# Four cross-attention layers on one core: a one-slot filling with row-wise softmax for the first slot, and earlier maxima for slot 5

## The chip, the cores and the metric

The kernel runs on one core of a Trainium2 chip. The metric is the device time of one execution in microseconds; lower is better. The engines are TensorE (PE, matmuls, into PSUM banks of 128 x 512 fp32), VectorE (DVE), ScalarE (ACT), GpSimd (POOL), and SyncE (SP), which issues most DMAs. ACT issues DMAs too.

## The reference, cut to what matters

Four cross-attention layers run in turn on x of shape (4, 256, 160), with a context of shape (4, 256, 256), 20 heads of width 8. A layer's keys and values come from the context, and different stretches of the context (text, image and other tokens) use different weights and have softmaxes of their own. In outline, for one batch element:

```python
q = heads(x @ W_q)                             # 20 heads of 8
text, ip = ctx[:-4], ctx[-4:]                  # layer 0: 252 text keys, 4 image keys
k, v = heads(text @ W_k), heads(text @ W_v)
p = softmax(q @ k.T / sqrt(8))                 # (20, 256, 252)
out = p @ v
# layer 0 adds an attention over the 4 image keys, whose scores also contain a
# cosine of (p @ text) with the image keys, weighted by a spatial mask
x = x + merge(out) @ W_out + b_out
```

Layer 1 has 77 text keys and 179 image keys, and its scores are steered by a map that is made from an attention over the text. Layers 2 and 3 are plain, with two and four softmaxes.

## The kernel before

A slot is one layer of one batch element: slot s is layer s // 4 of batch s % 4, 16 slots in all. A slot is worked off in 20 steps, one per head. All engines walk through the same steps (s, h) in a hand-written order; what is done beside the heads stands in tables. Slots below 0 are the filling, which has no heads of its own: it begins at FIRST = -3, so there are three such slots.

**Scores.** Keys K and queries Q of a slot are projected in fp32 (matmuls at L848 and L827) and split into three bf16 parts: ACT's high part (L1028), DVE's remainder `rest` (L1412), ACT's middle part, POOL's low part (L1585). SP stores the parts to DRAM and loads them back as stacks of 48 rows, `kstack` and `qstack`, from which one bf16 matmul gives scores of fp32 quality. This happens for slot s + 3 while slot s runs.

**Maxima.** The softmax needs the row maximum of each query. First the scores are made with queries on partitions (L725, two heads per unit, `score_for_max`), and DVE takes the maxima per segment (L1275; for layer 1 also the custom operation at L1290; for layer 0 it copies the image scores, L1279). A unit (a, j, u) is slot a, quad j of four heads, u one of two query halves and two heads. The maxima of a slot are split into three bf16 parts too (`split_maxima`), turned by TensorE (hop M, L908), sent through DRAM (`maxima_to_stack`), and become further rows of the stack. Then the scores are made again with keys on partitions, with the maxima subtracted in the same matmul (L741, `score_for_exp`), and ACT takes the exponential of 512 elements per head into `probs` (L1048). `FIRST_QUADS` and `score_units` say in which steps units are made; from slot 1 on slot s makes the quads s * 5 + 8 and the four after it, counted over all slots, so it works 8 quads ahead.

**Values.** In layer 0 (slots 0 to 3) `text_product` multiplies the probabilities of head h - 4 in step h with the whole text (L819): four matmuls with 269 columns in two PSUM banks of the three in TEXT_BANKS. ACT squares each result (L1081), DVE copies 13 columns out (L1313), and that frees the bank. In the later layers `values_product` works on quads (L796, L789).

**Hops.** Everything else goes over PSUM banks 5 and 6, which are called hops: K, Q, V (values), M, OUT, AT, WT, VIP and VW (image values of layer 0, L935 and L945), NORM, FULL, PT, SEM, SEMT (the steering of layer 1). `PLACES` gives the step of each hop by regime. In slots 0 to 3 there is only bank 5. The K, Q, V and OUT hops are long ones: their first half stands at the end of the step before. The remainder of a K or Q made in the last step of slot 3 is taken in slot 4.

```python
def hop_banks(s):
    return [5] if 0 <= s < B else [5, 6]
def score_banks(s):
    return [2, 3, 4] if s < 0 else [2, 3] if s < B else [2, 3, 7]
...
            pe.wait_ge(warm_zeroed, 1)
            for _ in range(3):
                mm(bank[0][:], probs[:, 0, 0, 0:P], probs[:, 0].rearrange("p c q -> p (c q)"), start=True, stop=True)
```

In the filling K and Q of slots 0, 1 and 2 are made one per slot of the filling, quads 0 to 3 of the maxima, V of slot 0, NORM and the first VIP. Slot 0 starts with its first `score_for_exp`, for which the turned maxima of quads 0 and 1 must be back from DRAM.

## Time and profile before

| what | us |
|---|---|
| time, median of 3 runs (lowest, highest) | 640.25 (639.57, 642.29) |
| profiled execution: its own time | 643.69 |
| its span, from the first to the last instruction | 641.9 |
| TensorE busy | 557.0 (87%) |
| VectorE busy | 390.3 (61%) |
| ScalarE busy | 385.7 (60%) |
| GpSimd busy | 153.4 (24%) |

The rows below come from that profiled execution. Busy shares are means over stages with different limits; the page's 40 slices are 16 us each. A row of a timeline that says "x4" is a group of four instructions, and its time reaches to the modelled end of the last, so that neighbouring groups overlap a little. A row that says "x16" for an fp32 matmul counts two instructions for each matmul of the code. In brackets stands how long the engine was idle before the group and who released it. The granted clock is a share of 2.4 GHz: 1.00 is that level, 0.50 is 1.2 GHz.

### The profile page before, as it was taken

To read this page: it belongs to the slowest core of one execution; us is meant where nothing else is said; L and a number is where in the kernel's file an instruction comes from. 1 tells how busy PE (TensorE), PEld (TensorE's weight loads), DVE (VectorE), ACT (ScalarE), POOL (GpSimd) and SP (SyncE) were. 2 spreads that over 40 slices of the span, in tenths; PEclk is the share of its full clock that TensorE was granted. 3 is DMA by queue.
4 is the path that set the end of the run, shared out by engine and by line. 5 is a ranking of instruction groups with operands and counts; after the bars stand their busy time and mean duration, and the time that the engine had idled before them with its cause. 6 is when DMAs were issued, how large, how long until landed. Compare 5 with 4: busy or idle time off the path is not lost.

```text
span 641.9 us, 12259 instructions
## 1 busy us (share of the span) xinstructions
PE 557.0 (87%) x4084; PEld 363.5 (57%) x4084; DVE 390.3 (61%) x1588; ACT 385.7 (60%) x963; POOL 153.4 (24%) x259
## 2 busy tenths in 40 slices
PE   8277999989999999997787978888899899888884
PEld 4134776767777777774454545455565565554442
DVE  1365556544455455428765899987867878768121
ACT  2123556676577567655845677786756665656661
POOL 6101100200110010004334475751411211112021
PEclk9555899999999999997776789899988999999997
DMA  4967410440171031003114041423533425310100
GB/s 136 239 113 178 114 56 23 122 98 8 32 200 51 3 86 42 9 16 85 29 39 92 10 119 34 105 65 77 131 71 71 110 71 106 77 29 0 28 11 10
DMA packets 61201, 46.45 MB, mean 72 GB/s; under 512 B 4281, under 2 KB 59641, under 8 KB 61141
## 3 DMA queue, kind: packets, MB, share of 16 engines
q1 hardware_dynamic: 58469, 43.62, 28.7%
q10 hardware_dynamic: 2672, 2.05, 1.3%
q8 instruction: 34, 0.56, 0.4%
q14 instruction: 26, 0.21, 0.1%
HBM read 28.05 MB, written 17.61 MB: 71 GB/s over the span
## 4 chain that ended last, share of the span: by engine, by line
PE 62%; DVE 19%; ACT 9%; issue 4%; DMA 3%; POOL 2%; SPq 0%; DVEq 0%; POOLq 0%; ACTq 0%
PE bank L819 21%; PE bank L827 8%; DVE negmax L1275 8%; PE bank L741 6%; PE bank L848 5%; PE bank L789 5%; PE bank L883 4%; PE bank L725 4%; ACT probs L1048 4%; PE bank L796 3%; DVE bank L1302 2%; DVE bank L1290 2%; DMA qstack<-q_dram 2%; DVE rest L1412 2%; PE bank L919 1%
## 5 line engine op out<-in xcount | busy, mean ns | idle before, releaser
L1275 DVE TENSOR_REDUCE negmax<-bank 128x2 f32<-128x154 f32 (+5 forms) x640 | 202.2, 369 | 19.2 <-PE bank L725 18.3
L1048 ACT ACTIVATE probs<-bank 128x512 f32<-128x512 f32 x280 | 153.8, 596 | 50.8 <-PE bank L741 34.5
L819 PE MATMUL bank<-early_late,probs 128*128 128x269 f32 x640 | 164.4, 402 | 3.8 <-DVE parts_out L1313 3.6
L819 PEld LDWEIGHTS bank<-early_late,probs 128*128 128x128 f32 x640 | 117.8, 191 | 36.2 <-issue 9.5
L1081 ACT ACTIVATE bank<-bank 128x256 f32<-128x256 f32 x160 | 59.4, 371 | 65.0 <-PE bank L819 63.8
L741 PE MATMUL bank<-qstack,kstack 54*128 54x256 bf16 (+1 forms) x640 | 66.1, 285 | 32.8 <-ACT probs L1048 13.0
L725 PE MATMUL bank<-kstack,qstack 48*128 48x256 bf16 x640 | 68.3, 291 | 16.0 <-DMA qstack<-q_dram 10.0
L1313 DVE COPY parts_out<-bank 128x13 f32<-128x13 f32 x160 | 26.0, 169 | 70.6 <-ACT bank L1081 70.0
L741 PEld LDWEIGHTS bank<-qstack,kstack 54*128 54x128 bf16 (+1 forms) x640 | 20.0, 95 | 85.5 <-ACT probs L1048 44.6
L1598 POOL TENSOR_TENSOR steered<-steered,semk 128x512 f32<-128x512 f32 x40 | 51.2, 1281 | 57.9 <-ACT steered L1028 57.9
L1576 POOL TENSOR_TENSOR early_late<-vals_wide,colscale 128x26 f32<-128x26 f32 x80 | 17.1, 236 | 174.2 <-PE bank L819 173.2
L1290 DVE CUSTOM_DVE_ANT_0 bank<-bank,semq 128x179 f32<-128x179 f32 x160 | 51.4, 362 | 0.0
L796 PE MATMUL bank<-probs,vals_mid 128*32 128x256 f32 x640 | 49.0, 429 | 0.0
L725 PEld LDWEIGHTS bank<-kstack,qstack 48*128 48x128 bf16 x640 | 33.4, 100 | 24.4 <-issue 14.0
L848 PE MATMUL bank<-ctxT,wk 128*80 128x77 f32 (+4 forms) x320 | 45.4, 289 | 1.8 <-DVE rest L1412 1.2
L1028 ACT ACTIVATE early_late<-bank 128x256 f32<-128x256 f32 (+1 forms) x60 | 27.4, 457 | 30.6 <-PE bank L789 17.8
L848 PEld LDWEIGHTS bank<-ctxT,wk 128*80 128x80 f32 x320 | 35.9, 166 | 11.9 <-issue 6.6
L827 PE MATMUL bank<-attnT,wo 80*80 80x256 f32 x128 | 36.5, 417 | 1.7 <-ACT wT L1028 0.7
L1302 DVE TENSOR_TENSOR bank<-bank,semk 128x512 f32<-128x512 f32 x40 | 27.8, 695 | 16.7 <-PE bank L741 16.5
L1585 POOL TENSOR_TENSOR ksplit<-rest,ksplit 80x512 bf16<-80x512 f32 x16 | 18.5, 1157 | 80.8 <-ACT ksplit L1028 80.8
L1417 DVE SCALAR_TENSOR_TENSOR xT<-bank,bo,xT 80x256 f32<-80x256 f32 x32 | 13.9, 475 | 38.5 <-PE bank L827 27.3
L827 PE MATMUL bank<-xT,wq 80*80 80x256 f32 x128 | 34.0, 405 | 2.5 <-DVE xT L1417 1.2
(117 smaller groups left out, 708.9 us busy)
## 6 DMA issues: line engine op xcount, KB each, us to landing
kstack<-k_dram SPq DMA_DIRECT2D x32, 240.0 KB
qstack<-q_dram SPq DMA_DIRECT2D x32, 240.0 KB, 4.7
k_dram<-ksplit SPq DMA_DIRECT2D x16, 240.0 KB, 3.7
q_dram<-qsplit SPq DMA_DIRECT2D x16, 240.0 KB, 2.3
k_dram<-ksplit SPq DMA_DIRECT2D x16, 160.0 KB, 2.9
q_dram<-qsplit SPq DMA_DIRECT2D x16, 160.0 KB, 2.0
early_late<-in_text SPq DMA_DIRECT2D x4, 512.0 KB
early_late<-in_text SPq DMA_DIRECT2D x4, 496.0 KB
```

The costliest lines, as they stand in the source:

```text
L725: return mm(out[:, i * T:(i + 1) * T], qstack[r0:r0 + ROWS, batch(a), 2 * j + i, qt * P:(qt + 1) * P], kstack[r0:r0 + ROWS, batch(a), 2 * ...
L741: return mm(bank[plan.st[s * H + h][0]][:, c * S:(c + 1) * S], kstack[r0:r0 + rows, batch(s), h // 2, c * P:(c + 1) * P], qstack[r0:r0 + r ...
L796: ins = mm(bank[4][i * rows:(i + 1) * rows, 0:S], buf[:, s % 2, part, h, :], probs[:, (s * H + h) % 8, part, :], start=(part == 0), stop=( ...
L819: ins = mm(out[:, 0:E + COLS], probs[:, n % 8, c, qt * P:(qt + 1) * P], text[:, batch(s) % 2, n % RING, c, 0:E + COLS], start=(c == 0), st ...
L827: ins = mm(out[0:HALF, half * cols:(half + 1) * cols], w[:, k, half * HALF:(half + 1) * HALF], src[:, k, :], start=(k == 0), stop=(k == 1 ...
L848: ins = mm(out[0:HALF, part * T + a:part * T + z], wk[l][:, g, e, part * HALF:(part + 1) * HALF], ctxT[:, e, b * T + a:b * T + z], start=( ...
L1048: nc.scalar.activation(probs[:, n % 8].rearrange("p c q -> p (c q)"), source, ACT.Exp, scale=SCALE).then_inc(probs_ready, 1)
L1081: nc.scalar.activation(y, y, ACT.Square, accum_out=norm2[:, s % 2, qt, h:h + 1]).then_inc(y_squared, 1)
L1275: return nc.vector.tensor_reduce(dst[:, :, g:z], src[:, :, lo:hi].rearrange("p s (g k) -> p s g k", g=z - g), AX.X, ALU.max, negate=True)
L1290: ins = nc.vector.tensor_tensor_reduce(out=x, in0=x, in1=semq[:, a % 2, qt * T + lo:(qt + 1) * T], scale=-1.0, scalar=3.0e38, op0=ALU.add, ...
L1302: tt(scores, scores, semk[:, s % 3], ALU.add).then_inc(st_steered[0], 1)
L1598: tt(scores, scores, semk[:, s % 3], ALU.add).then_inc(st_steered[1], 1)
```

## The change

The filling has one slot (FIRST = -1). In it only K and Q of slot 0 are made, with NORM and V. K and Q of slots 1 to 3 are made in slot 0, and so are both VIP.

Slot 0 no longer makes its scores twice. The scores with queries on partitions are the only ones: DVE takes the maxima (`row_maxima`, negated, and scaled into a bias), ACT takes exponentials of the 252 text keys with that bias, query by query, into `rows` (`exponentials_by_row`, two operations per unit), and TensorE turns them in blocks of 128 x 128 fp32 (`rows_turned`, eight transposes per pair of heads) into the banks from which ACT then copies `probs`. The first two quads (DIRECT = 2, eight units) don't go through the stacks at all: `score_direct` is one fp32 matmul of 80 rows by 512 columns with whole queries `qfull` and keys `kmask`, which DVE has masked by head (`mask_keys`, 80 x 1024 elements for each quad). The other three quads of slot 0 use the stacks, in slot 0 itself. Slot 0 has no maxima to turn and store; slot 1 has its in two groups.

The units move: 8 in the filling (16 before), 28 in slot 0 (36), 36 in slot 1 (20), 20 in slot 2 (20), 28 in slot 3 (20), 12 in slot 4 (20). Slot 3 now makes all that slot 5 needs, and slot 4 has none in its first eight steps. The query remainder of the last step of slot 3 is taken by DVE in slot 3's tail, among its last text copies.

ACT issues all its loads ahead of its first operation: image keys, query weights, x of batch 0, the head mask, six constants, two weights of values, and context and x of batches 1 to 3. SP sends the text of batch 0 (1 MB with its copies) ahead of slot 0's parts. NORM is first of all hops, with one of three warming matmuls behind it. Of the three big zero fills on POOL, that of `vals_mid` stands at step 12 of slot 0, as `kmask` lies in the same memory. `rows` shares memory with the tiles of layer 1's steering.

```diff
-FIRST_QUADS = {-2: [[], [], [0], [1], [2]], -1: [[3], [], [], [], []], 0: [[4, 5], [6, 7], [8, 9], [10], [11, 12]]}
...
+DIRECT = 2
+def quad_units(a, j, order=(0, 1, 2, 3)):
+    return [(a, j, u) for u in order]
+def first_units():
+    own = [quad_units(0, j) for j in range(QUADS)]
+    second = [unit for j in range(QUADS) for unit in quad_units(1, j, (1, 0, 3, 2))]
+    third = [unit for j in range(QUADS) for unit in quad_units(2, j)]
+    fourth = [unit for j in range(3) for unit in quad_units(3, j)]
+    table = {-1: {h: [] for h in range(H)}, 0: {h: [] for h in range(H)}, 1: {h: [] for h in range(H)}}
+    for j in range(DIRECT):
+        table[-1][4 + 4 * j] = own[j][:2]
+        table[-1][5 + 4 * j] = own[j][2:]
+    for j in range(DIRECT, QUADS):
+        for step, units in enumerate((own[j][:1], own[j][1:2], own[j][2:])):
+            table[0][4 * j - 4 + step] = units
+    for h, count in ((8, 1), (9, 1), (11, 2), (12, 1), (13, 1), (15, 2), (16, 2), (17, 2), (18, 2), (19, 2)):
+        table[0][h] = table[0][h] + [second.pop(0) for _ in range(count)]
+    for h in range(2):
+        table[1][h] = [second.pop(0) for _ in range(2)]
+    for h in range(2, 12):
+        table[1][h] = [third.pop(0) for _ in range(2)]
+    for h in (12, 13, 14, 16, 17, 18):
+        table[1][h] = [fourth.pop(0) for _ in range(2)]
+    return table
+FIRST_UNITS = first_units()
+LATER_QUADS = {3: [[23], [24], [25, 26], [27, 28], [29]], 4: [[], [], [30], [31], [32]]}
...
-    return [(0, 2), (2, QUADS)] if a == 0 else [(0, QUADS)]
+    return [] if a == 0 else [(0, 2), (2, QUADS)] if a == 1 else [(0, QUADS)]
...
-    "filling": dict(K=[1], Q=[3], V=[13], M=[16]),
-    "before": dict(K=[1], Q=[5], NORM=[7], VIP=[7]),
-    "first": dict(K=[2], VW=[6, 10], VIP=[8], V=[11], M=[4, 13], Q=[18]),
+    "filling": dict(K=[1], Q=[3], NORM=[0], V=[7]),
+    "first": dict(K=[1, 6, 15], Q=[3, 9, 18], VIP=[8, 11], VW=[10, 14], V=[12], M=[17]),
+    "second": dict(FULL=[0], PT=[4], K=[2], LATE=[3, 5], SEM=[6], SEMT=[8], V=[11], M=[4, 14], AT=[9], WT=[15], OUT=[17],
+                   EARLY=[16, 19], Q=[19]),
...
-SPLIT_FIRST = {-2: [(15, 0, 0)], -1: [], 0: [(3, 0, 1), (11, 1, 0)]}
+SPLIT_FIRST = {-1: [], 0: [(16, 1, 0)], 1: [(3, 1, 1), (12, 2, 0)]}
...
-        keys["K"] = [("K", ahead)]
-        keys["Q"] = [("Q", ahead)]
+    made = [0] if s < 0 else [1, 2, 3] if s == 0 else [ahead] if ahead is not None else []
+    keys["K"] = [("K", x) for x in made]
+    keys["Q"] = [("Q", x) for x in made]
...
-FIRST, LAST = -3, SLOTS
+IMAGE["second"] = IMAGE["text"]
+FIRST, LAST = -1, SLOTS
...
-    return [2, 3, 4] if s < 0 else [2, 3] if s < B else [2, 3, 7]
+    return [2, 3, 4, 7] if s < 0 else [2, 3] if s < B else [2, 3, 7]
...
+        kmask = vals_mid[0:HALF].rearrange("p i c h k -> p (i c h k)")[:, 0:DIRECT * 4 * T]\
+            .rearrange("p (j e x) -> p j e x", j=DIRECT, e=2)
+        headmask = sb("headmask", [HALF, NS])
...
+            sp.wait_ge(text_zeroed, 1)
+            load_text(0)
+            first_to_stack()
+            load(wo[:], "wo", loaded_wo)
+            keys_to_stack(1)
+            queries_to_stack(1)
+            sp.dma_start(wq[:, 1:NL], t["wq"][:, 1:NL]).then_inc(loaded_wq[1], 16)
+            load_later(0)
+            load_text(1)
+            keys_to_stack(2)
+            queries_to_stack(2)
+            maxima_to_stack(1, 0)
+            keys_to_stack(3)
+            queries_to_stack(3)
+            for s in range(1, LAST):
                 load_later(s)
...
+                if a == 0 and j < DIRECT and u == 0:
+                    pe.wait_ge(direct_ready, 1)
+                    if j == 0:
+                        pe.wait_ge(keys_masked, 1)
+                    else:
+                        taken(pe, ("K", 0))
                 if last is not None:
-                    pe.wait_ge(s_free, last + 1)
-                elif b == 7:
+                    pe.wait_ge(s_free, plan.unit[last][0] + 1)
+                    if last[0] == 0:
...
+                        pe.wait_ge(rows_ready, row_units(last[1], last[2]))
...
+            def score_direct(j, u):
+                qt, half = heads_of(u)
+                return mm(bank[plan.unit[(0, j, u)][1]][:], qfull[:, half, qt * P:(qt + 1) * P], kmask[:, j, half],
+                          start=True, stop=True)
...
+            def rows_turned(h):
+                if h == 0:
+                    pe.wait_ge(loaded_const, 16 * CONSTANTS)
+                pe.wait_ge(rows_ready, row_units(h // 4, 3))
+                for i in range(2):
+                    last = plan.st[h + i][1]
+                    if last is not None:
+                        scores_left(pe, last)
+                    out = bank[plan.st[h + i][0]]
+                    for c in range(KT):
+                        for qt in range(QT):
+                            ins = nc.tensor.transpose(out[:, c * S + qt * P:c * S + (qt + 1) * P],
+                                                      rows[:, h // 4 % 2, qt, h % 4 + i, c * P:(c + 1) * P], ident[:])
+                    ins.then_inc(st_full, 1)
...
+            warm(2)
...
+                    if (s, h) == (FIRST, 0):
+                        warm(1)
...
+            act.dma_start(ip_keys[:], t["image_keys"]).then_inc(loaded_ip, 16)
             act.dma_start(wq[:, 0], t["wq"][:, 0]).then_inc(loaded_wq[0], 16)
             load_x(act, 0)
-            load_ctx(act, 1)
-            load_x(act, 1)
+            act.dma_start(headmask[:], t["headmask"]).then_inc(loaded_mask, 16)
+            for name, dst in (("segmask", segmask), ("ident", ident), ("identb", identb),
+                              ("spatial", spatial), ("bo", bo), ("ipmask", ipmask)):
+                act.dma_start(dst[:], t[name]).then_inc(loaded_const, 16)
+            act.dma_start(wv_keys[:], t["wv_keys"]).then_inc(loaded_w[0], 16)
+            act.dma_start(wvip[:], t["wvip"]).then_inc(loaded_w[0], 16)
+            for b in range(1, B):
+                load_ctx(act, b)
+                load_x(act, b)
...
+                if s == 0:
+                    copy(dst, source).then_inc(probs_ready, 1)
+                    return
+                nc.scalar.activation(dst, source, ACT.Exp, scale=SCALE).then_inc(probs_ready, 1)
+            def exponentials_by_row(j, u):
+                qt, half = heads_of(u)
+                source = bank[plan.unit[(0, j, u)][1]]
+                act.wait_ge(rowmax_ready, row_units(j, u))
+                if j >= 2:
+                    act.wait_ge(st_full, st_count(0, 4 * (j - 2) + 3))
+                text_keys = SEGS[0][0][1]
+                for i in range(2):
+                    h = half + 2 * i
+                    ins = nc.scalar.activation(rows[:, j % 2, qt, h, 0:text_keys], source[:, i * T:i * T + text_keys],
+                                               ACT.Exp, bias=row_bias(qt, 4 * j + h), scale=SCALE)
+                ins.then_inc(rows_ready, 1)
...
                     nc.scalar.activation(ipn[:, 1], ipn[:, 0], ACT.Sqrt).then_inc(root_ready, 1)
+                    act.wait_ge(ones_ready, 1)
+                    nc.scalar.activation(fused[:, 2, 0, 0, 0:1], ones[:, 0:1], ACT.Exp)
                 elif kind in ("K", "Q"):
                     act.wait_ge(hop_full, n + 1)
+                    if key == ("K", 0):
+                        act.wait_ge(keys_masked, 1)
+                    if key == ("Q", 0):
+                        copy(qfull[:].rearrange("p h q -> p (h q)"), src[0:HALF]).then_inc(direct_ready, 1)
...
+                if key == ("K", 0):
+                    act.wait_ge(keys_rest, 1)
+                else:
+                    taken(act, key)
                 copy(parts[:, 1], rest[:]).then_inc(rest_ready, 1)
...
+                    for a, *unit in score_units(s, h):
+                        if a == 0:
+                            if unit == [0, 0]:
+                                act.wait_ge(rows_zeroed, 1)
+                            exponentials_by_row(*unit)
...
+            def row_maxima(j, u):
+                qt, half = heads_of(u)
+                n, b, _ = plan.unit[(0, j, u)]
+                dve.wait_ge(s_full, n + 1)
+                src = bank[b][:].rearrange("p (s t) -> p s t", s=2)
+                h0 = 4 * j + half
+                raw = negmax[:, 0, qt, h0:h0 + 3:2]
+                mark(nc.vector.tensor_reduce(raw, src[:, :, 0:SEGS[0][0][1]], AX.X, ALU.max, negate=True), "row")
+                nc.vector.tensor_copy(s_ip[:, 0, qt].rearrange("p (s e) n -> p s e n", e=2)[:, 2 * j:2 * j + 2, half, :],
+                                      src[:, :, T - NIP0:T]).then_inc(s_free, 1)
+                marked("row")
+                ts(negmax[:, 0, qt, 2 * H + h0:2 * H + h0 + 3:2], raw, SCALE, None, ALU.mult).then_inc(rowmax_ready, 1)
+            def mask_keys(j, src):
+                k = src[0:HALF].rearrange("p (e t) -> p e t", e=2).unsqueeze(2).broadcast_to([HALF, 2, 2, T])
+                heads = headmask[:, 2 * j:2 * j + 2].unsqueeze(1).unsqueeze(3).broadcast_to([HALF, 2, 2, T])
+                return tt(kmask[:, j].rearrange("p e (s t) -> p e s t", s=2), k, heads, ALU.mult)
             def maxima(a, j, u):
+                if a == 0:
+                    row_maxima(j, u)
+                    return
...
+                        mask_keys(0, src).then_inc(keys_masked, 1)
...
-                    tt(left, src[0:HALF].rearrange("p (h t) -> p h t", h=2), parts[:, 0], ALU.subtract).then_inc(hop_taken[hb], 1)
+                    ins = tt(left, src[0:HALF].rearrange("p (h t) -> p h t", h=2), parts[:, 0], ALU.subtract)
+                    if key == ("K", 0):
+                        ins.then_inc(keys_rest, 1)
+                        ins = mask_keys(1, src)
+                    ins.then_inc(hop_taken[hb], 1)
...
+                    if s * H + h != B * H:
+                        for key in parts_at(s * H + h):
+                            hop(key)
...
+                        if h == H - 4:
+                            for key in parts_at(B * H):
+                                hop(key)
...
+                    if (s, h) == (0, 12):
+                        pool.wait_ge(s_full, 4 * DIRECT)
+                        nc.gpsimd.memset(vals_mid[:], 0.0).then_inc(vals_zeroed, 1)
```

## Rows read from the trace of the kernel before

**Rows 1.** Page, part 2: TensorE's granted clock in 40 equal slices of the span.
```profile
PEclk9555899999999999997776789899988999999997
```

**Rows 2.** Chain that ended last, 0 to 70 us: start us, us, what.
```profile
1.21 6.30 DMA ctxT<-in_ctxT
...
18.39 7.62 DMA qstack<-q_dram
```

**Rows 3.** Busy us (and instructions) of each engine by stage, then clock, DMA share, GB/s.
```profile
26.00:52.30 26.30, 19.11 (x80) 11.45 (x82) 16.14 (x67) 6.75 (x12) 3.09 (x6) 0.50 0.79 182
52.30:64.50 12.20, 8.72 (x49) 4.93 (x48) 7.78 (x29) 3.11 (x6) 0.05 (x1) 0.50 0.69 146
64.50:111.10 46.60, 46.08 (x254) 33.57 (x252) 27.60 (x122) 25.99 (x88) 4.25 (x15) 0.96 0.25 64
111.10:165.30 54.20, 52.35 (x295) 39.48 (x294) 27.41 (x125) 36.01 (x117) 6.89 (x24) 1.00 0.28 69
...
222.70:289.00 66.30, 64.06 (x353) 49.06 (x354) 30.51 (x176) 43.55 (x142) 6.66 (x22) 1.00 0.16 37
289.00:333.00 44.00, 33.50 (x230) 19.31 (x232) 32.62 (x143) 27.21 (x56) 16.09 (x14) 0.75 0.21 50
```

**Rows 4.** Timeline of TensorE's matmuls: start us, us, what, [idle before, releaser].
```profile
1.45 5.49 PE L983 MATMUL bank<-probs 128*128 128x512 f32 x6 [1.45 <-DVE probs L1477]
7.56 2.43 PE L848 MATMUL bank<-ctxT,wk 128*80 128x252 f32 x16 [0.62 <-DMA ctxT<-in_ctxT]
...
14.25 1.93 PE L827 MATMUL bank<-xT,wq 80*80 80x256 f32 x8 [0.26 <-DVE rest L1412]
...
63.53 0.61 PE L741 MATMUL bank<-qstack,kstack 54*128 54x256 bf16 x4 [1.74 <-DVE negmax L1275]
...
64.50 3.95 PE L819 MATMUL bank<-early_late,probs 128*128 128x269 f32 x8
...
70.83 0.39 PE L741 MATMUL bank<-qstack,kstack 54*128 54x256 bf16 x4
71.06 0.38 PE L725 MATMUL bank<-kstack,qstack 48*128 48x256 bf16 x4
71.37 2.08 PE L819 MATMUL bank<-early_late,probs 128*128 128x269 f32 x8
...
79.27 1.25 PE L935 MATMUL bank<-ip_keys,wvip 128*80 128x160 f32 x8
...
151.91 0.38 PE L951 MATMUL bank<-ident,fused 128*80 128x128 f32 x2
```

**Rows 5.** Timeline of ScalarE (ACT) and its DMA issues (ACTq), 0 to 75 us.
```profile
1.91 0.61 ACTq L556 DMA_DIRECT2D ctxT<-in_ctxT  x1
...
10.03 0.59 ACT L1028 ACTIVATE ksplit<-bank 80x512 bf16<-80x512 f32 x1 [5.53 <-PE bank L848]
...
15.02 0.45 ACTq L1197 DMA_DIRECT2D identb<-in_identb  x1
...
49.37 1.28 ACT L1098 ACT_TABLE_LOAD   x1
50.66 0.22 ACT L1098 ACTIVATE ipn<-ipn 128x16 f32<-128x16 f32 x1
```

**Rows 6.** Timeline of VectorE (DVE), filling and slot 4.
```profile
10.73 0.69 DVE L1412 TENSOR_TENSOR rest<-bank,ksplit 80x512 f32<-80x512 f32 x1 [9.33 <-ACT ksplit L1028]
...
26.85 0.74 DVE L1275 TENSOR_REDUCE negmax<-bank 128x2 f32<-128x504 f32 x2
...
290.03 0.31 DVE L1275 TENSOR_REDUCE negmax<-bank 128x2 f32<-128x154 f32 x1
...
290.82 0.32 DVE L1275 TENSOR_REDUCE negmax<-bank 128x2 f32<-128x154 f32 x1
```

**Rows 7.** Busy time in the single us from 17 to 18, columns as in rows 3.
```profile
17.00:18.00 1.00, 0.00 (x0) 0.00 (x0) 0.00 (x0) 0.00 (x0) 0.00 (x0) 0.56 0.62 125
```

**Rows 8.** Timeline of TensorE's matmuls, slot 4.
```profile
297.60 0.61 PE L741 MATMUL bank<-qstack,kstack 54*128 54x256 bf16 x4 [2.69 <-DVE negmax L1290]
```

179 lines of the change are left out of this document (88 added, 91 removed).

## The prediction

> **What bounds the kernel now.** I read the page first, then the chain of work that ended last over the first 70 us, then busy time by stage, then the engines' timelines around the edit. The page's clock row [rows 1] has TensorE at half level in slices 1 to 3 (16 to 64 us), then at 0.8 to 0.9, and at 0.6 to 0.8 from 288 to 368 us. In those two stretches TensorE isn't the bound, and the change edits just their surroundings. In the chain [rows 2] the reader is to see two DMA waits early, 6.30 us for the context and 7.62 us for query rows that come back from DRAM. By stage [rows 3] the filling (0 to 52.3 us) has little TensorE work for its length, the first four heads of slot 0 (52.3 to 64.5) run at clock 0.50, and from 64.5 to 289 TensorE is busy for nearly all of each stage: 46.08 of 46.60, 52.35 of 54.20, 64.06 of 66.30. That stretch is TensorE's sum of work. Whatever is added there costs its full time; whatever is hidden in DVE or ACT costs nothing. From 289 to 333 (slot 4) TensorE is busy for 33.50 of 44.00 at clock 0.75 and DVE for 32.62: a chain of short waits through DVE sets the pace.
>
> **Part 1, the filling of one slot in place of three: when does the first text product start?** Before, it starts at 64.50 [rows 4].
>
> TensorE: two warming matmuls, NORM, one more. Six instructions (three matmuls) took 5.49 [rows 4], so 1.83 each; with NORM this ends near 8.0, no earlier than the context lands. K of batch 0 takes 2.4 and Q 1.93 [rows 4]: 12.3.
>
> ACT: all its 18 DMA issues now stand ahead of its first operation. At 0.45 for a constant and 0.61 for a context [rows 5], about 9.6 us from 0.74: 10.3. Then NORM's Sqrt with its table (1.28 and 0.22), then the table of Exp and one element (1.28, 0.2) [rows 5]: 13.3. DVE waits in its queue for the root (11.8), needs 0.4 for the reciprocal and the scale, and only then masks the keys. The mask is 80x1024 elements, twice the 80x512 of 0.69 [rows 6], so 1.2 to 1.3: 13.5. ACT's high copy of K (0.59 [rows 5]) to 14.1, DVE's rest to 14.8, ACT's middle copy to 15.4, the whole queries to 16.0. So the direct scores begin near 16.0, as against 26.0 (18.39 + 7.62 [rows 2]) for the first scores before. The added wait in ACT's queue (issues and tables) is 3.3 us here; if the tables overlapped nothing it could be 4, if the issues were cheaper 1.
>
> The Trainium skill ("ScalarE: Activation LUTs", What ACT_TABLE_LOAD costs) adds about 1.38 us of drain to each table switch; by it the direct scores would start 2.8 us later. In this trace the root follows its 1.28 us load at once [rows 5], so the trace disagrees, and I take the trace.
>
> Direct scores: 8 matmuls of 80x512 in fp32. No row has that shape; the nearest is the warming 128x512, 1.83 at half clock. TensorE has been idle for 3.7 us by then. The clock was at 0.56 in the us from 17 [rows 7], after work had ended at 16.2 [rows 4], so they start at half level. It rose between the text product at 64.50 (3.95 for eight instructions) and the one at 71.37 (2.08), after work that knows no gap from 63.53 on [rows 4]; so I let it rise 4.5 us in. Two and a half matmuls at 1.83, five and a half at half of that, and the values hop between them (1.35): 16.0 + 4.6 + 5.0 + 1.35 = 27. DVE needs one reduce of 504 elements and two small operations for each, 0.9 to 1.0 [rows 6], and ACT two exponentials of 252 keys (a copy of 512 elements takes 0.59 [rows 5], so 0.3 to 0.5), so neither passes TensorE. If the clock stays low the eight cost 14.6 and the values 2.7: 33.
>
> Slot 0's first steps: three groups of eight transposes, K of batch 1, Q of batch 1, one unit. Two transposes take 0.38 [rows 4], of which some is a tail that the next matmul overlaps (four scores take 0.39, yet the next group starts after 0.23): 0.11 to 0.19 each. I take 0.16: 3 x 1.28 + 2.4 + 1.93 + 0.15 = 8.3. First text product: **35.0**, bounds 33 and 43. Gained up to here: 64.5 - 35.0 = 29.5.
>
> **Part 2, what the saturated stretch pays back.** At full clock, from there to the end of slot 3:
> - transposes instead of the bf16 scores of slot 0, 7 pairs of heads: (1.28 - 0.23) x 7 = 7.4 (0.23 is from the pair's scores to the next units [rows 4]; at 0.11 for a transpose it is 4.6, at 0.19 9.0);
> - K of batches 2 and 3, which were made before this stretch: 2 x 2.37 [rows 4] = 4.7; Q of batch 2: 1.9; image values of the first two batches (L935): 1.25;
> - 16 units of maxima now in slot 1 that stood in the filling: 0.31 for two [rows 4], 2.5; slot 3's 8 more: 1.2; half a pair in slot 0: 0.15;
> - one transposed group of maxima leaves slot 0 and one comes to slot 1: nothing.
> Sum 19.1. The first text product no longer runs at half clock (3.95 against 2.08 [rows 4]): -1.9. **+17.2**.
>
> Stalls. In slots 0 to 3 the hops share one PSUM bank, and a long hop is begun at the end of the step before. A hop in step h followed by a long one in h+1 makes TensorE wait for the evacuation; there was one such place in slot 0 and it is the 0.52 of 46.60 - 46.08 [rows 3]. Now there are four or five (VIP at 8 and Q at 9, VIP at 11 and V at 12, VW at 14 and K at 15, M at 17 and Q at 18): +2.4. ACT in slot 0 gains 12 units of row exponentials (0.6 to 1.0 each) and two more batches' parts. Per pair of heads I count 5.3 of ACT against 7.3 of TensorE, so it isn't the bound, but it holds the squares that free three text banks: +2, bounds 0 and 7. DVE gains 16 x 0.74 = 12 us in slot 1, where it was busy 27.41 of 54.20, and 8 x 0.79 in slot 3, where it was busy 30.51 of 66.30 [rows 3, 6]: in steps of two units it needs 1.8 of TensorE's 2.35, so it is covered except beside the image stages: +1.1, bounds 0 and 4. If that cover were gone, all 12 would count. Together **+5.5**, bounds 2 and 14.
>
> The DMAs: SP sends the 1 MB of text ahead of slot 0's own rows, and these are needed for quad 2 (step 4 of slot 0, about 34.8). The last part of Q is made near 19, stored by 22; rows came 7.62 after their issue [rows 2], so they land at 30. Covered by 4 to 5 us. Later stores on SP stand behind maxima_to_stack(1, 0), but the rows they bring are used half a slot or more later. The changed order also puts 640 KB of layer 1's weights there; needed a slot later: nothing.
>
> The masks of the keys are read from vals_mid, whose zero fill moves to POOL at step 12: POOL was busy 4.25 of 46.60 there [rows 3]: nothing.
>
> **Part 3, slot 4.** The third pair's scores waited 2.69 for DVE's minimum of the units (L1290), and the clock fell to 0.50 in it [rows 8]. A unit of layer 1 takes DVE 0.79, from its reduce at 290.03 to the next unit's [rows 6]; eight leave the first eight heads: 6.3 us of DVE work. Q's remainder (0.69) goes ahead of them, so K's product of slot 7 need no longer wait for it (1.2 us in that stage). What is left in these heads is about 13 of ACT and two chains through table loads, so not all of it is gained. Lower bound 0 if those chains end last anyway, upper 8 if the clock also stays up. I take **-4.5**, nearer the middle.
>
> **Sum.** -29.5 + 17.2 + 5.5 - 4.5 = -11.3. The profiled execution took 643.69: 632.4. The median shown is 640.25, 3.44 less; in its terms **629**. Slots 5 to 15 only shift.
>
> **Rivals.**
> - *Clock (slower).* The rows are turned by 80 transposes in slot 0. If these keep TensorE at 1.2 GHz, each us of the roughly 58 us of work between the first text product and slot 1 costs another; from about 11 us on (a fifth of the slot) the change loses, and with the whole slot at half level it ends near 687, with a third of it near 648. Against it: the pair at 151.91 stood in a stretch of clock 1.00 [rows 3, 4], though with text products round it, as here too; transposes are 1.28 of each pair's 7.3. The Trainium skill speaks for it ("TensorE: Matmul & The Clock Gate", Part 4: PE-mode transpose): transposes don't count as busy for the clock. No stretch here is mostly transposes, so the trace doesn't settle it. Chance 0.07.
> - *DMA.* Text, weights and contexts crowd the first 25 us, and slot 0's rows come 5 to 8 us later than needed. For it: rows took 7.62 with another slot's stores beside them [rows 2], and now 1 MB of text stands just ahead in their own queue and three contexts in ACT's. Against it: those are asked for before 11 us, and the rows only at 22. Then about 635. Chance 0.13.
> - *Queues.* In slots 0 and 1 ACT's and DVE's order hold back text banks more than I allow, 8 us or more in all. It is then 637 to 642, no change to be seen. Chance 0.10.
> - *More.* The stalls stay near 2, slot 4's clock stays up: 621. Chance 0.13.
> - *Forecast*, 0.57, its own range 624 to 634.
>
> **How the numbers follow.** A half per cent, 3.2 us, is about what can be told from no change. Faster by that (below 637): forecast, more, DMA nearly whole, a little of queues: 0.83. Same: the rest of queues and DMA: 0.09. Slower: the clock and the worst of queues: 0.08. The range that leaves out 2 in 10 reaches from half of "more" to most of "queues": 618 to 639.
>
> **What would show it.** Direct scores starting near 16 and the first at 1.8; slot 0's first transposes near 27; the first text product near 35; the rest of slot 0 longer by about 18 (46.6 before); slot 1 starting near 99 instead of 111, slot 4 near 282 instead of 289; slot 4 of 39 to 40. TensorE idle in slots 0 to 3 near 11. It is wrong if slot 0's clock is under 0.9 after 35, if TensorE waits for kstack or qstack at step 4 or 8, or if its idle before a text product is more than 5 us in slot 0.

## The result, and the profile after

The changed kernel takes **649.88 us** (median of 4 runs, 646.78 to 653.53); the kernel before took 640.6 (4 runs, 639.57 to 642.29) beside it. The ratio of after to before is 1.014 with a 95% interval of 1.010 to 1.018: slower, where 629 and faster was forecast. Ratios, here and below, leave out executions over 1.5% slower than the fastest of the same kernel; medians and ranges keep them. The profiled execution of after took 647.49, with a span of 645.6; that of before 643.69 and 641.9.

The first part of the change did what was asked of it. Timeline of TensorE after, from the filling to the first text product (columns as in [rows 4]):

```profile
9.16 1.93 PE L925 MATMUL bank<-xT,wq 80*80 80x256 f32 x8
18.49 7.20 PE L793 MATMUL bank<-vals_mid,qfull 80*128 80x512 f32 x8 [7.39 <-ACT qfull L1138]
25.48 1.99 PE L981 MATMUL bank<-wv_keys,ctxT 128*128 128x176 f32 x8
27.30 3.60 PE L793 MATMUL bank<-vals_mid,qfull 80*128 80x512 f32 x8
30.73 1.04 PE L816 MATMUL bank<-ident,shared 128*128 128x128 f32 x8
...
38.53 1.85 PE L917 MATMUL bank<-early_late,probs 128*128 128x269 f32 x7
```

The direct scores start at 18.49. The first four (eight instructions, since each fp32 matmul is recorded twice) take 7.20, the second four 3.60: they cross the change of clock. The first text product starts at 38.53, where it was 64.50 in [rows 4]: 26.0 us earlier. Where these went is seen by stage (columns as in [rows 3]; the stages are slot 0 from its first text product, slot 1, slot 3, slot 4):

```profile
38.50:109.40 70.90, 60.94 (x329) 44.88 (x328) 31.18 (x125) 37.50 (x117) 9.85 (x19) 0.95 0.37 91
109.40:168.90 59.50, 56.93 (x329) 40.10 (x328) 40.19 (x181) 36.76 (x118) 7.21 (x24) 1.00 0.31 72
...
226.30:293.90 67.60, 66.20 (x369) 49.37 (x370) 37.08 (x216) 43.17 (x140) 6.69 (x22) 1.00 0.15 37
293.90:338.60 44.70, 33.66 (x215) 18.84 (x214) 27.88 (x103) 27.09 (x58) 15.81 (x14) 0.72 0.19 49
338.60:375.20 36.60, 30.02 (x248) 17.83 (x246) 27.23 (x126) 24.01 (x52) 18.55 (x20) 0.83 0.25 58
```

Against [rows 3]: the rest of slot 0 took 46.6 and takes 70.9 (+24.3); slot 1 took 54.2 and takes 59.5 (+5.3); slot 3 starts 3.6 later than before and takes 67.6 against 66.3 (+1.3); slot 4 takes 44.7 against 44.0 (+0.7). Slot 5, not in [rows 3], took 38.95 before at a clock of 0.72 (the row below) and takes 36.6 at 0.83. The end comes 3.7 later in the span. TensorE isn't busy for 9.96 us of slot 0, where it was 0.52 before.

```profile
333.00:371.95 38.95, 33.83 (x244) 18.89 (x244) 27.93 (x126) 24.30 (x53) 18.27 (x20) 0.72 0.24 54
```

What TensorE waited for in slot 0 after (38.5 to 109.4: us in total, times, longest):

```profile
PE bank L799 <- ACT shared L1175: 5.1, 4, 2.0
PE bank L925 <- ACT maxT L1138: 1.2, 1, 1.2
PE bank L799 <- DMA qstack<-q_dram: 1.0, 1, 1.0
PE bank L925 <- DVE vbT L1559: 0.7, 1, 0.7
```

L1175 is the new exponential by query. TensorE may put new scores into a bank only when ACT has read the old ones from it, and there are two such banks in slot 0 (`score_banks`), so a unit of rows that is late on ACT stops TensorE two units on. One of the four waits cost more than its length (TensorE's timeline and ACT's, then single us with the granted clock as third value from the end):

```profile
66.62 0.43 ACT L1138 ACTIVATE vw<-bank 80x320 f32<-80x320 f32 x1 [1.24 <-PE bank L1042]
66.96 1.53 ACT L1175 ACTIVATE shared<-bank,negmax 128x252 f32<-128x252 f32 x4
```

```profile
68.59 0.61 PE L799 MATMUL bank<-kstack,qstack 48*128 48x256 bf16 x4 [2.00 <-ACT shared L1175]
69.13 3.96 PE L917 MATMUL bank<-early_late,probs 128*128 128x269 f32 x8
72.88 2.07 PE L1032 MATMUL bank<-ip_keys,wvip 128*80 128x160 f32 x8
...
82.22 0.39 PE L799 MATMUL bank<-kstack,qstack 48*128 48x256 bf16 x4 [2.02 <-ACT shared L1175]
```

```profile
66.00:67.00 1.00, 0.58 (x5) 0.30 (x3) 0.00 (x0) 0.38 (x2) 0.00 (x0) 1.00 0.95 170
67.00:68.00 1.00, 0.00 (x0) 0.00 (x0) 0.00 (x0) 1.00 (x4) 0.00 (x0) 0.85 1.27 202
68.00:69.00 1.00, 0.41 (x4) 0.16 (x4) 0.00 (x0) 0.49 (x2) 0.00 (x0) 0.50 0.48 141
...
74.00:75.00 1.00, 0.95 (x5) 0.65 (x3) 0.01 (x1) 0.11 (x1) 1.00 (x1) 0.73 0.02 5
```

Four row exponentials stood behind ACT's copy of VW, for which ACT itself had waited 1.24 us; TensorE idled for 2.00 us, and the clock fell to 0.50 at 67.7 and came back at 74.5. The text product behind it took 3.96 instead of 2.08 [rows 4], the image values 2.07 instead of 1.25 [rows 4]: another 2.7 us. The last of the four waits, 2.02 us before 82.22, has the same releaser and nearly the same length, and no fall came with it (the clock is 1.00 from 81 to 92). So a fall of the clock behind such a wait isn't certain.

### The profile page after: what moved, and what is told of

It reads as the page before. It is cut to its first block, busy times and chain, and to the rows that moved or that the text cites. A ratio compares the mean times of both kernels' runs of the same rounds, so it can differ in the third digit from the quotient of the medians.

```text
span 645.6 us, 12389 instructions
## 1 busy us (share of the span) xinstructions
PE 561.2 (87%) x4122; PEld 367.4 (57%) x4122; DVE 394.1 (61%) x1583; ACT 399.2 (62%) x1003; POOL 153.9 (24%) x260
## 3 DMA queue, kind: packets, MB, share of 16 engines
q10 hardware_dynamic: 2912, 2.07, 1.5%
## 4 chain that ended last, share of the span: by engine, by line
PE 58%; DVE 20%; ACT 11%; issue 5%; POOL 2%; DMA 2%; ACTq 2%; SPq 0%; DVEq 0%; POOLq 0%
PE bank L917 19%; PE bank L925 8%; DVE negmax L1431 8%; PE bank L831 5%; PE bank L886 4%; ACT probs L1162 4%; PE bank L981 4%; PE bank L799 4%; PE bank L946 3%; PE bank L893 2%; DVE bank L1458 2%; DVE bank L1446 2%; PE bank L793 2%; DVE rest L1572 2%; DMA qstack<-q_dram 1%
## 5 line engine op out<-in xcount | busy, mean ns | idle before, releaser
L1431 DVE TENSOR_REDUCE negmax<-bank 128x2 f32<-128x154 f32 (+3 forms) x600 | 187.4, 366 | 19.9 <-PE bank L799 19.0
L1162 ACT ACTIVATE probs<-bank 128x512 f32<-128x512 f32 x260 | 143.0, 596 | 46.4 <-PE bank L831 27.1
L917 PE MATMUL bank<-early_late,probs 128*128 128x269 f32 x640 | 167.3, 404 | 2.5 <-DVE parts_out L1469 2.2
L917 PEld LDWEIGHTS bank<-early_late,probs 128*128 128x128 f32 x640 | 116.6, 191 | 36.6 <-issue 11.4
L831 PE MATMUL bank<-qstack,kstack 54*128 54x256 bf16 (+1 forms) x600 | 60.6, 279 | 34.1 <-ACT probs L1162 18.3
L799 PE MATMUL bank<-kstack,qstack 48*128 48x256 bf16 x624 | 63.3, 277 | 6.5 <-ACT shared L1175 5.1
L1764 POOL TENSOR_TENSOR shared<-shared 128x512 f32<-128x512 f32 x40 | 51.2, 1283 | 55.8 <-ACT shared L1138 55.8
L1446 DVE CUSTOM_DVE_ANT_0 bank<-bank,shared 128x179 f32<-128x179 f32 x160 | 51.4, 362 | 0.0
L946 PE MATMUL bank<-ctxT,wk 128*80 128x77 f32 (+4 forms) x320 | 40.9, 273 | 0.6 <-ACT vw L1138 0.6
L799 PEld LDWEIGHTS bank<-kstack,qstack 48*128 48x128 bf16 x624 | 31.0, 97 | 15.9 <-issue 10.7
L1458 DVE TENSOR_TENSOR bank<-bank,shared 128x512 f32<-128x512 f32 x40 | 27.8, 695 | 16.7 <-PE bank L831 16.7
L1581 DVE SCALAR_TENSOR_TENSOR xT<-bank,bo,xT 80x256 f32<-80x256 f32 x32 | 13.9, 475 | 36.7 <-PE bank L925 27.5
L886 PE MATMUL bank<-probs,vals_wide 128*64 128x256 f32 (+1 forms) x320 | 33.1, 391 | 0.8 <-ACT early_late L1138 0.8
```

What stands on the lines that cost most here:

```text
L799: return mm(out[:, i * T:(i + 1) * T], qstack[r0:r0 + ROWS, batch(a), 2 * j + i, qt * P:(qt + 1) * P], kstack[r0:r0 + ROWS, batch(a), 2 * ...
L831: return mm(bank[plan.st[s * H + h][0]][:, c * S:(c + 1) * S], kstack[r0:r0 + rows, batch(s), h // 2, c * P:(c + 1) * P], qstack[r0:r0 + r ...
L886: ins = mm(bank[4][r:r + wide, shifted * S:(shifted + 1) * S], columns[:, k:k + wide], probs[:, (s * H + h) % 8, part, :], start=(part == ...
L917: ins = mm(out[:, 0:E + COLS], probs[:, n % 8, c, qt * P:(qt + 1) * P], text[:, batch(s) % 2, n % RING, c, 0:E + COLS], start=(c == 0), st ...
L946: ins = mm(out[0:HALF, part * T + a:part * T + z], wk[l][:, g, e, part * HALF:(part + 1) * HALF], ctxT[:, e, b * T + a:b * T + z], start=( ...
L1162: nc.scalar.activation(dst, source, ACT.Exp, scale=SCALE).then_inc(probs_ready, 1)
```

## The experiments

Each was timed in five rounds against the kernel before on its chip (medians of before: 640.99 for the first four, 641.7 for the next four, 640.78 for the last three).

**1. The part at slots 3 and 4 alone.** The kernel before with that part of the diff (slot 3 makes eight more units, Q's remainder moves into slot 3's tail):

```diff
+LATER_QUADS = {3: [[23], [24], [25, 26], [27, 28], [29]], 4: [[], [], [30], [31], [32]]}
...
-    quads = FIRST_QUADS[s][j] if s in FIRST_QUADS else ...
+    quads = LATER_QUADS[s][j] if s in LATER_QUADS else FIRST_QUADS[s][j] if s in FIRST_QUADS else ...
...
+                    if s * H + h != B * H:
+                        for key in parts_at(s * H + h):
+                            hop(key)
...
+                        if h == H - 4:
+                            for key in parts_at(B * H):
+                                hop(key)
```

> The kernel before with the last part of the change alone: slot 3 makes all maxima of slot 5, slot 4 makes none in its first eight steps, and the query remainder is taken in slot 3's tail. Theory of the prediction (VectorE's 6.3 us of maxima set the pace of slot 4): slot 4 shorter by 4 to 5 us, slot 3 longer by 1 to 2, time 637 to 638. My theory now (the trace of the changed kernel shows in slot 4 a 128x40 product of VectorE at 2.17 us where it took 0.13 before, beside GpSimd's steering, and waits for ScalarE's probabilities): slot 4 gains nothing, slot 3 loses 1 to 2, time 641 to 643.

Measured: 640.45 (638.44 to 648.78, and one execution of 2756.1), ratio 0.9999 (0.9977 to 1.0022). Its profile has slot 3 at 67.6 (+1.3), slot 4 at 42.5 (-1.5) and slot 5 at 36.7 (-2.3, clock 0.83 against 0.72). So in one trace it gains 2.5 us, and in time nothing that can be told.

**2. The other part alone.** The changed kernel with that part undone:

```diff
-LATER_QUADS = {3: [[23], [24], [25, 26], [27, 28], [29]], 4: [[], [], [30], [31], [32]]}
+LATER_QUADS = {}
...
```

> The changed kernel with that last part undone. If the tail part gains what was predicted, this is 3 us slower than the changed kernel (about 653); if it costs 1 to 2 us or nothing, this is 645 to 650 and the loss against the kernel before is all in the filling and slots 0 and 1.

Measured: 651.32 (647.77 to 652.33), ratio 1.0142 (1.0119 to 1.0165): the whole loss is in the first part. Slot 0 has the same 5.1 us of waits on the rows, two of them of 2.00 and 2.02, but here none let the clock fall: the rest of slot 0 takes 68.3 at a clock of 1.00, 2.6 less than in after.

```profile
38.60:106.90 68.30, 58.09 (x329) 42.91 (x328) 31.18 (x125) 37.50 (x117) 9.85 (x19) 1.00 0.39 94
```

That prices the fall, and it also answers the clock rival: all 80 transposes were in this kernel, 56 of them in a stretch at full clock. Slot 4 took 48.8 here, against 44.0 in before with the same instructions (clock 0.71 against 0.75). So two profiled executions can differ in slot 4 by more than the 4.5 us that were forecast for it, and what one pair of profiles shows of slot 4 is weak evidence.

**3. The row exponentials ahead of the squares and copies, in slot 0.** The same instructions in another order in ACT's queue:

```diff
+                    if s == 0:
+                        for a, *unit in score_units(s, h):
+                            if a == 0:
+                                exponentials_by_row(*unit)
                     done = behind(s, h)
...
-                    for a, *unit in score_units(s, h):
+                    for a, *unit in score_units(s, h) if s < 0 else []:
```

> The changed kernel, with ScalarE's row exponentials of slot 0 moved ahead of the squares and hops of the same step instead of behind them. Theory A (in slot 0 TensorE waits for score banks that the row exponentials free too late, 5.1 us in four waits, and the clock falls to half level after one of them): the waits go, slot 0 runs at clock 1.00 from 35 us on, slot 0 shorter by 5 to 9 us, time 641 to 644. Theory B (the transposes don't count as work for the clock): the clock falls in slot 0 all the same, gain under 3 us. Theory C (ScalarE is the bound of slot 0): the order changes nothing.

Measured: **641.6** (639.08 to 644.43), ratio 1.0018 (0.9999 to 1.0037). One edit of order gives back nearly all of the 1.1 to 1.4% that the change lost. TensorE's waits in slot 0 (38.4 to 103.3) and that stage:

```profile
PE bank L799 <- DMA qstack<-q_dram: 2.1, 1, 2.1
PE bank L925 <- ACT maxT L1138: 1.2, 1, 1.2
PE bank L946 <- ACT vw L1138: 0.7, 1, 0.7
...
```

```profile
38.40:103.30 64.90, 59.18 (x329) 44.07 (x328) 31.37 (x125) 37.31 (x117) 9.83 (x19) 0.97 0.41 98
```

The waits on L1175 are gone, and slot 0 is 6.0 shorter: 5.1 of waits and the 2.6 or 2.7 that the clock had cost, less 1.1 that TensorE now waits longer for the query rows and what came with this wait of 2.1, a clock at half from 54.2 to 57.6. So slot 0 didn't run at full clock throughout, as theory A had it. Experiment 9 has the same order, a wait of 2.08 in this place and no fall; there the rest of slot 0 takes 63.2.

**4. ACT's 14 later loads issued by SP, behind the text.** In after ACT issues 18 DMAs before its first operation, the last ending at 12.72:

```diff
...
-                act.dma_start(dst[:], t[name]).then_inc(loaded_const, 16)
-            act.dma_start(wv_keys[:], t["wv_keys"]).then_inc(loaded_w[0], 16)
-            act.dma_start(wvip[:], t["wvip"]).then_inc(loaded_w[0], 16)
...
             load_text(0)
+                sp.dma_start(dst[:], t[name]).then_inc(loaded_const, 16)
+            sp.dma_start(wv_keys[:], t["wv_keys"]).then_inc(loaded_w[0], 16)
+            sp.dma_start(wvip[:], t["wvip"]).then_inc(loaded_w[0], 16)
...
             first_to_stack()
```

> The changed kernel, with the fourteen loads behind the head mask (six constants, two weights, contexts and x of batches 1 to 3) issued by SyncE after the text instead of by ScalarE ahead of its first operation. Theory (ScalarE's queue of issues, until 12.75 us, is what sets the start of the direct scores at 18.5): the direct scores start near 13, the first text product near 33 instead of 38.5, time 4 to 6 us less than the changed kernel. Rival (the DMAs themselves, or the key mask and the parts, set it): start moves by under 2 us.

Measured: 646.01 (639.04 to 651.91), ratio 1.0032 (0.9997 to 1.0067), about 1% below the change's 1.014. The direct scores start at 12.50, 6.0 earlier, and yet the first text product starts at 38.35 in the profiled execution:

```profile
12.50 7.19 PE L801 MATMUL bank<-vals_mid,qfull 80*128 80x512 f32 x8 [2.14 <-ACT qfull L1138]
19.77 2.71 PE L989 MATMUL bank<-wv_keys,ctxT 128*128 128x176 f32 x8
22.28 7.04 PE L801 MATMUL bank<-vals_mid,qfull 80*128 80x512 f32 x8
29.10 1.91 PE L824 MATMUL bank<-ident,shared 128*128 128x128 f32 x8
```

Both halves of the scores and the first transposes ran at half level; the clock was at 1.00 in the us from 10, at 0.50 in that from 12, and back only at 32. The executions say that this isn't always so: three at a mean clock of 0.948 or 0.949 took 639.0 to 640.5, two at 0.924 and 0.926 took 647.4 and 646.2. The edit moves the start; in the profiled execution the later return of the clock took nearly all of that back before the first text product.

**5. The changed kernel again**, as the ground for its companions.

> The changed kernel again, nothing altered. It gives the ground for its companions on the same chip. Theory: 647 to 651 us, ratio about 1.014; the profile again has about 5 us of TensorE waits on ACT's row exponentials (bank, shared) in slot 0, and in slot 4 the two DVE operations beside GpSimd's steering (a product of 128x40 and a copy) take 2.2 and 1.3 us in place of 0.14 and 0.23. Rival: these were accidents of one profiled execution, and another shows neither.

Measured: 648.51 (645.98 to 651.45), ratio 1.0111 (1.0071 to 1.0152). The profiled execution, the slowest of the six, starts its direct scores at 19.19 and takes 71.1 for slot 0's rest and 46.7 for slot 4 at a clock of 0.69. Slot 0 has 4.6 us of waits on the rows in three waits; the two of 2.00 and 2.02 were each followed by a fall of the clock. The two long DVE operations are there again (1.95 and 1.31).

**6. Slot 4's first image stages at head 6.** The timeline of after has the same two DVE operations in slot 1 (124 us) and in slot 4 (302 to 308 us, with GpSimd and ACT):

```profile
124.12 0.14 DVE L1478 TENSOR_TENSOR nrm<-parts_out 128x40 f32<-128x40 f32 x1
124.18 0.23 DVE L1479 COPY dots<-parts_out 128x160 f32<-128x160 f32 x1
...
302.71 2.17 DVE L1478 TENSOR_TENSOR nrm<-parts_out 128x40 f32<-128x40 f32 x1
...
303.54 2.48 POOL L1764 TENSOR_TENSOR shared<-shared 128x512 f32<-128x512 f32 x2
...
304.81 1.31 DVE L1479 COPY dots<-parts_out 128x160 f32<-128x160 f32 x1
...
306.82 0.69 DVE L1458 TENSOR_TENSOR bank<-bank,shared 128x512 f32<-128x512 f32 x1
307.55 0.60 ACT L1162 ACTIVATE probs<-bank 128x512 f32<-128x512 f32 x1 [2.91 <-DVE bank L1458]
```

The two take 3.1 us more than in slot 1, while GpSimd steers, and the steering of the next head (L1458) and its exponential wait behind them. The edit:

```diff
-    "after text": dict(DVE=[(4, 1), (5, 0), (7, 0), (7, 1), ...], ROOT=6, EXP=10)
+    "after text": dict(DVE=[(6, 1), (6, 1), (7, 0), (7, 1), ...], ROOT=7, EXP=10)
```

> The changed kernel with the first two DVE stages of slot 4's image path moved from heads 4 and 5 to head 6 (the root to 7). Theory (DVE beside GpSimd): in slot 4 the small product and the copy no longer stand beside GpSimd's two steering operations and take 0.14 and 0.23, steer of the next head ends near 304 less what it gained, ACT's exponentials come 2.5 us earlier and slot 4 takes about 42 in place of 44.7: 2 to 3 us less than the changed kernel, about 646. Rival (dependence, not contention): the two operations are long wherever they stand and slot 4 stays at 44 to 45; or the wait only turns into one on the later image stages.

Measured: 645.33 (643.58 to 647.43), ratio 1.0063 (1.0041 to 1.0085), 3.2 us below the changed kernel on that chip (the intervals of the two ratios overlap a little). Slot 4 takes 42.4. The product now takes 1.16, begun in the second half of GpSimd's pair (304.17 to 306.67), and the copy, behind it, 0.23:

```profile
304.17 2.50 POOL L1764 TENSOR_TENSOR shared<-shared 128x512 f32<-128x512 f32 x2
...
305.60 1.16 DVE L1478 TENSOR_TENSOR nrm<-parts_out 128x40 f32<-128x40 f32 x1
306.68 0.23 DVE L1479 COPY dots<-parts_out 128x160 f32<-128x160 f32 x1
```

In both kernels a small DVE operation that meets GpSimd ends when GpSimd's ends. But the first experiment had the long ones too (1.96 and 1.32) and a slot 4 of 42.5, at a clock of 0.79, while experiments 2 and 11 had short ones (0.13 and 0.14) and slots 4 of 48.8 and 53.1. So the profiles don't say how much of slot 4's length they carry.

**7. Experiments 3 and 4 together.**

> The changed kernel with two edits together: slot 0's row exponentials ahead of ACT's squares and copies in each step, and ACT's 14 filling loads issued by SP. Theory (each removes its own wait): direct scores start at 12.5, slot 0 after the first text product takes 65 us. If the clock comes back by 24 us the first text product starts at 33 and the time is 636; if it stays half until 32 as it did in the profiled execution with SP's loads alone, 38 and 641. Rival: the two edits share their gain and it is no better than the first alone, 641.6.

Measured: **637.9** (634.52 to 640.05), ratio 0.9942 (0.9913 to 0.9971). Direct scores at 13.10, clock back at 23, first text product 33.98, slot 0's rest 64.9. The first kernel that beats the one before.

**8. Experiment 3, and seven warming matmuls in the idle stretch before the direct scores.**

```diff
+                    if (s, h) == (FIRST, 3):
+                        warm(7)
```

> The changed kernel with slot 0's row exponentials early, and seven more warming matmuls (128x512 in fp32, results unused) behind Q in the filling, where TensorE was idle for 6.9 us before the direct scores. Theory (the idle time drops the clock, and the direct scores pay for it): the clock stays full from the projections through the direct scores; eight of these take about 7.3 us in place of 10.8, the first text product starts at 35 and the time is 638, 3.5 below the kernel with early rows alone (641.6). Rival (direct scores of 80 rows keep the clock at half themselves, or DVE and ACT set their pace): the eight still end near 29 and the time stays at 641 to 642.

Measured: 639.65 (634.88 to 649.23), ratio 0.9946 (0.9906 to 0.9986). Not settled: in the profiled execution (645.21, 5.6 above the median) the warming ended at 16.5, 2.02 before the direct scores, the clock fell at 18.7, just after they had begun, and the first four took 7.08. Three executions of 634.9 to 636.8 had mean clocks of 0.954 to 0.956, three of 640.2 to 643.1 had 0.935 to 0.944.

**9. Experiments 3, 4 and 6 together.**

> The changed kernel with three edits: slot 0's row exponentials early, the filling's loads on SP, and slot 4's first image stages at head 6. Theory (each edit removes its own wait): with the first two it ran at a ratio of 0.994; the third took 2.3 us from slot 4 when it stood alone, and takes the same here: slot 4 about 42.4, ratio 0.990 to 0.991, near 635.5. Rival (what slot 4 gains is lost behind it or in the clock): slot 4 stays over 44 or slot 5 grows, ratio 0.994.

Measured: 637.11 (632.67 to 643.1), ratio 0.9941 (0.9912 to 0.9971), where 0.990 to 0.991 was expected and the rival had 0.994: the rival. Slot 4 takes 43.6 against 44.7 in experiment 7, and no more of it reaches the time than the spread lets one see. The clock did not fall in slot 0:

```profile
34.71:97.90 63.19, 57.50 (x330) 42.86 (x330) 31.40 (x125) 37.16 (x116) 9.82 (x19) 1.00 0.41 102
```

**10. The same with three warming matmuls in the gap of 2.15 us.** The edit is that of experiment 8 with `warm(3)`.

> The kernel with all three edits, and three more warming matmuls (128x512 in fp32, results unused) behind Q in the filling, where TensorE is idle for 2.15 us before the direct scores. Theory (the idle stretch is what drops the clock): the clock is at full level through the direct scores, the eight take 7.3 us in place of 11, the first text product starts at 31 to 32 and the time is 3 us below the kernel without them, 632 to 633, with the executions closer together. Rival (the chain DVE and ACT sets their pace, or the scores themselves do not hold the clock): the scores end no earlier than before, and the time is within 1 us.

Measured: **633.2** (629.79 to 637.41, 6 runs), ratio **0.9884** (0.9835 to 0.9933). This is the fastest version, but its interval overlaps that of experiment 9 (0.9912 to 0.9971). TensorE's timeline without the three (experiment 9) and with them:

```profile
9.60 1.93 PE L933 MATMUL bank<-xT,wq 80*80 80x256 f32 x8
13.68 6.94 PE L801 MATMUL bank<-vals_mid,qfull 80*128 80x512 f32 x8 [2.15 <-ACT qfull L1138]
20.42 2.55 PE L989 MATMUL bank<-wv_keys,ctxT 128*128 128x176 f32 x8
22.76 4.32 PE L801 MATMUL bank<-vals_mid,qfull 80*128 80x512 f32 x8
```

```profile
10.15 2.74 PE L1088 MATMUL bank<-probs 128*128 128x512 f32 x6
12.73 3.60 PE L801 MATMUL bank<-vals_mid,qfull 80*128 80x512 f32 x8
17.72 2.18 PE L989 MATMUL bank<-wv_keys,ctxT 128*128 128x176 f32 x8 [1.39 <-DMA wvip<-in_wvip]
19.69 4.61 PE L801 MATMUL bank<-vals_mid,qfull 80*128 80x512 f32 x8
```

The first four scores take 3.60 in place of 6.94. From the start of the scores to the first transposes it is 11.4 in place of 13.2, since TensorE now waits 1.39 for weights that SP sends late, and after that wait the clock is at half all the same, from 18.3 to 21.7, so that the second four take 4.61. The first text product starts 1.97 earlier (32.74 against 34.71), and slot 1 starts at 97.88 against 97.90: what the warming gained is gone again, since in slot 0 a wait of 2.38 for query rows was followed by a fall (49.0 to 52.4) and the wait of 2.08 in experiment 9 wasn't. The two spans differ by 2.4 (630.6 and 633.0), and slot 4 alone by 2.5: 41.1 at a clock of 0.86 against 43.6 at 0.71, in which the three matmuls have no known part. So the profiles show what the matmuls do for the direct scores, and no gain from them in the whole; that the time is the expected 632 to 633 is partly luck.

**11. Experiment 7 with the part at slots 3 and 4 undone.**

> The kernel with slot 0's row exponentials early and the filling's loads on SP (ratio 0.994), with the part at slots 3 and 4 undone. Theory (the part at slots 3 and 4 is worth 1 to 3 us, but only in the trace's terms and not in the time): slot 3 takes 66.2 in place of 67.6, slot 4 46 to 49 in place of 44.7, and the ratio is 0.994 to 0.998. Rival (that part costs nothing and brings nothing): the ratio is 0.994 with slot 4 at 44 to 45.

Measured: 638.44 (636.41 to 643.41), ratio 0.9966 (0.9935 to 0.9996), inside the interval of experiment 7. Its profiled execution (642.21) has slot 4 at 53.1 with a clock of 0.60, where 44.0 [rows 3] had 0.75. Its two DVE operations are short (0.14 for the product). Whether the part at slots 3 and 4 is worth 1 us or nothing stays open.

## Why the prediction was wrong

The sum stood at 632.4 for the profiled execution, which took 647.49: 15.1 off. Step by step, in us of the trace:

| step | predicted | measured | off |
|---|---|---|---|
| direct scores start | 16.0 | 18.49 | +2.5 |
| from there to the first text product | 19.0 | 20.04 | +1.0 |
| slot 0: work of TensorE, net | +13.5 | +12.0 (experiment 2, no fall of the clock) | -1.5 |
| slot 0: waits, clock | +4.4 | +12.3 | +7.9 |
| slot 1 | +3.2 | +5.3 | +2.1 |
| slot 3 | +1.6 | +1.3 | -0.3 |
| slots 4 and 5 | -4.5 | -1.6 | +2.9 |
| the rest | 0 | +0.4 | +0.4 |

**The step that failed is the stalls of part 2: "ACT in slot 0 ... it isn't the bound, but it holds the squares that free three text banks: +2, bounds 0 and 7".** I summed ACT's work per pair of heads (5.3 against 7.3), and that ACT isn't the bound was right: it was busy 37.5 of 70.9. But I looked only at the squares, which hold text banks. The new exponentials hold the score banks, of which there are two, and they were put last in their step, behind squares and hop copies. The four waits are 5.1, and the clock fell in one, 2.7 more: 7.8, above the term's 2 and its upper bound too. The row of the 2.69 us wait in slot 4 [rows 8] had shown that the clock can fall in such a wait, and I used it only there. Experiment 3 shows the cause: with the order changed the waits on the rows are gone, and the ratio is 1.002 in place of 1.011 (experiment 5) or 1.014. In experiment 9, with that order and no fall, the rest of slot 0 is 16.6 longer than before (63.2 against 46.6), where the terms gave 17.9. That a fall came with one wait of 2.00 and none with the other of 2.02 is chance, as far as these traces show. The hops' stalls were 3.5 in place of 0.5 + 2.4: right in kind, a little more.

**The work of slot 0 was sized well.** TensorE is busy 58.09 in slot 0 of experiment 2 against 46.08, +12.0 for transposes, K twice, Q and image values, less the cold first product; the same terms gave 13.5. A transpose cost 0.12 to 0.13, not 0.16, and there are 56 of them. Slot 1's 16 units cost 3.2 (L799 and L725, 7.0 against 3.8), not 2.5, and 1.5 us of waits on DVE's maxima came with them (those on DVE's text copies shrank from 1.9 to 1.1) where I had given 1.1 to slots 1 and 3 together.

**The start of the direct scores.** The 18 issues on ACT lasted to 12.72, not 10.3:

```profile
4.45 1.35 ACTq L1129 DMA_DIRECT2D spatial<-in_spatial  x1
5.83 1.14 ACTq L1129 DMA_DIRECT2D bo<-in_bo  x1
7.00 0.66 ACTq L1129 DMA_DIRECT2D ipmask<-in_ipmask  x1
...
12.75 1.28 ACT L1226 ACT_TABLE_LOAD   x1 [12.75 <-issue]
14.04 0.22 ACT L1226 ACTIVATE ipn<-ipn 128x16 f32<-128x16 f32 x1
```

My 0.45 held for most and not for three. The root follows the table load at once, as in [rows 5], so the drain that the Trainium skill gives ("ScalarE: Activation LUTs", What ACT_TABLE_LOAD costs) isn't seen here either. The rest of the chain (1.22 for the masks, 0.59, 0.69, 0.63, 0.58) was as forecast. The clock came back 8 us into the direct scores, not 4.5: +1.3.

**Slot 4.** The wait that was to go did go: the 2.69 us on DVE's minimum of the units [rows 8] is absent, and K of slot 7 no longer waits. But the waits on `probs` grew from 2.7 to 7.9 us (longest 3.4): with the maxima gone the chain of GpSimd's steering, DVE's and ACT's exponential ends last there. DVE's 3.1 us of held-up operations (302.7 to 306.1) delay the exponential at 307.55, but the longest wait ends at 301.37, ahead of them, and is 3.4 in experiment 6 too. I had named these chains ("two chains through table loads") and still took -4.5. The Trainium skill speaks to the held-up ones ("GPSIMD Engine Reference", Specifications): GpSimd shares its SBUF interfaces with VectorE, and DVE instructions that have two SBUF inputs or run in a 2-port perf mode contend with it. The trace agrees for the product of two inputs, 2.17 against 0.14; the copy has one input and took 1.31 against 0.23, and no run shows whether it ran in such a mode.

**The rivals.** *Clock*: not what happened. Slot 0's rest had a clock of 0.95, 1.00 in experiment 2, with all its transposes. The rule of the Trainium skill ("TensorE: Matmul & The Clock Gate", Part 4: PE-mode transpose), that transposes don't count as busy, made no difference that shows here, where they are 7.4 of 60.9 us of work. *DMA*: a wait of 1.0 us at step 4, which I had called covered by 4 to 5; 2.1 once the rest was faster. *Queues*, 0.10, was the right mechanism with the wrong bank and too small a price: "8 us or more in all" was to give no change. By experiment 3 it cost 6 to 8, on top of a first text product that was 3.5 late and slots 4 and 5 that gave 1.6 in place of 4.5. Three terms missed to the same side, which a range of 618 to 639 didn't hold. With four edits on top of the change, of the row exponentials' order, the issues, slot 4's image stages and the gap (experiment 10), the ratio is 0.988, in the terms of the 640.25 shown about 632.8: still above the 629, and of a kernel that the prediction wasn't about.

## What to carry to other kernels

For a new operation, ask first which buffer it frees, how many of these there are, and what stands ahead of it in its engine's queue; the engine's busy share doesn't answer that. Put the operation that releases a bank for TensorE ahead of the ones that don't. When a serial part ahead of TensorE's work gets shorter, look at what the clock does behind the gap that remains: in the profiled execution of experiment 4 it took back nearly all of 6 us. Spare matmuls in the gap kept the next scores at full level (3.60 in place of 6.94); that they gain time in the whole isn't shown. And take more than one profile before a stage's length is read as the effect of an edit: slot 4 took 44.0, 48.8 and 53.1 us in three kernels in which its instructions were the same (before, experiments 2 and 11).
